# Preactivated Laplace convolution: PSUM seeded with x by ScalarE, rows of three padded streams, channel sums on TensorE

### Which function is being tuned?

```python
def _gn(v, G=32, eps=1e-5):
    g = v.reshape(B_, G, C_ // G, H_, W_)
    m = jnp.mean(g, axis=(2, 3, 4), keepdims=True)
    s = jnp.var(g, axis=(2, 3, 4), keepdims=True)
    return ((g - m) / jnp.sqrt(s + eps)).reshape(v.shape)

def _L0_conv_ref(x, merge_w, merge_b):
    # lap = [[0,-1,0],[-1,4,-1],[0,-1,0]] for each channel, padding 1
    edges = conv_depthwise(x, lap)
    y = conv_1x1(x + edges, merge_w)
    return y + merge_b[None, :, None, None]

x = x + _L0_conv_ref(_gn(x), L0_conv_merge_w, L0_conv_merge_b)
```

### What was edited?

The kernel is written anew. The host packs x into DRAM so that a row in SBUF is three padded streams of 130 columns (390 elements a partition), zeros in the pads and one row of its neighbour half above or below; a load is one DMA of 8 rows (128 partitions of 8 x 390 f32; 9 rows for the first and last chunk of an image), a store another, and the host unpacks. The ring holds 99 rows; 12 chunks are asked for ahead, each later load waits for a store to land. The mean is added to the pads by VectorE. The stencil's three VectorE instructions work on whole flat rows, pads included; VectorE also copies the carried row of q, and does the algebra of mean, deviation and weights, which GpSimd and ScalarE did in part. ScalarE copies x into PSUM ("seed") ahead of the matmuls of a pair of 4 rows a stream, which add to it; the identity matmul and VectorE's eviction are gone, and ScalarE evicts all three streams. The sums of channels 0 to 127 are taken by TensorE with a 0/1 matrix of 32 columns; ScalarE takes all squares and the sums of channels 128 to 191, each pair of 4 rows followed by one statistics step of the next image, four steps early. There are two PSUM buffers (pairs), two z and one q.

```diff
+SUB = 8
+SUBS = HALF // SUB
+PAIR = SUB // 2
+TILE = PAIR * W
+NSUB = B * SUBS
+AHEAD = 12
+STEPS = 2 * SUBS
+EARLY = 4
+SUMS_AT = (0, 2, 4, 5, 7, 8, 10, 11)
...
         @block.sync
+            def load(g):
+                img, c = divmod(g, SUBS)
+                first, last = chunk_rows(c)
+                a, b = (first + 1) * P * ROW, (last + 1) * P * ROW
+                sp.dma_start(flat(img, first, last - first),
+                             x[img, a:b].rearrange("(p n) -> p n", p=P)).then_inc(loaded[g % AHEAD], 16)
...
+            for g in range(NSUB):
+                img, s = divmod(g, SUBS)
+                sp.wait_ge(evacuated, 2 * (g + 1))
+                sp.dma_start(out[g], flat(img, SUB * s, SUB)).then_inc(stored, 16)
+                after = [k for k in (g + AHEAD - 1, g + AHEAD)
+                         if k < NSUB and k >= AHEAD and (k % SUBS < 3) == (k == g + AHEAD - 1)]
+                if after:
+                    sp.wait_ge(stored, 16 * (g + 1))
+                    for k in after:
+                        load(k)
...
         @block.scalar
+            def statistics(img, k):
+                c, kind = divmod(k, 2)
+                landed(act, SUBS * img + c)
...
+                if kind == 0:
+                    op = act.activation(unused[:, 0:2 * n].rearrange("p (t r c) -> p t r c", t=2, c=W),
+                                        rows[:, 0:2], ACT.Square, accum_out=mine[:, 0])
+                else:
+                    op = act.activation(unused[:, 2 * n:3 * n].rearrange("p (r c) -> p r c", c=W),
+                                        rows[:, 2], ACT.Square, accum_out=mine[:, 2])
+                    if img > 0:
+                        op = act.activation(unused[:, 3 * n:4 * n].rearrange("p (r c) -> p r c", c=W),
+                                            rows[:, 2], ACT.Identity, accum_out=mine[:, 1])
...
+            def seed(p):
...
+                if p > 1:
+                    act.wait_ge(evacuated, p - 1)
+                rows = data(img, SUB * s + PAIR * h, PAIR)
+                act.copy(ps[:, p % 2, :, :].rearrange("p t (r c) -> p t r c", c=W), rows).then_inc(seeded, 1)
+
+            def evacuate(p):
...
+                act.wait_ge(mixed_a, p + 1)
...
+                act.activation(rows[:, 0:2], ps[:, p % 2, 0:2, :].rearrange("p t (r c) -> p t r c", c=W),
+                               ACT.Identity, bias=bias[:, img % 2, 0:1])
+                act.wait_ge(mixed_b, p + 1)
+                act.activation(rows[:, 2], ps[:, p % 2, 2, :].rearrange("p (r c) -> p r c", c=W),
+                               ACT.Identity, bias=bias[:, img % 2, 1:2]).then_inc(evacuated, 1)
...
+            for p in range(2 * NSUB):
+                img, j = divmod(p, 2 * SUBS)
+                evacuate(p)
+                if p + 2 < 2 * NSUB:
+                    seed(p + 2)
+                after, k = divmod(j + EARLY, STEPS)
+                if img + 1 + after < B:
+                    statistics(img + 1 + after, k)
+                if j == 12 and img + 1 < B:
+                    deviation(img + 1)
...
         @block.vector
+            def neighbour_sum(g):
+                n = SUB * ROW
+                dve.wait_ge(q_ready, g + 1)
+                if g > 1:
+                    dve.wait_ge(mixed_b, 2 * (g - 1))
+                dve.tensor_tensor(z[:, g % 2, 1:n - 1], q[:, 1:n - 1], q[:, ROW + 2:ROW + n],
+                                  ALU.add).then_inc(s_ready, 1)
...
+            for g in range(NSUB):
+                img, s = divmod(g, SUBS)
+                neighbour_sum(g)
+                if s == 0:
+                    stencil(g)
+                    carry(g)
+                    total_bias(img)
+                    neighbours(g + 1)
+                elif s < SUBS - 1:
+                    carry(g)
+                    neighbours(g + 1)
+                    stencil(g)
+                elif img + 1 < B:
+                    reduce_sums(img + 1)
+                    stencil(g)
+                    means_and_first_pads(img + 1)
+                    neighbours(g + 1)
+                    scales(img + 1)
+                    other_pads(img + 1)
                 else:
+                    stencil(g)
...
         @block.tensor
+            def sum_channels(img, c):
...
+                for t in range(2):
+                    for h in range(2):
+                        n = 2 * t + h
+                        op = pe.matmul(xsum[SEL * n:SEL * (n + 1), :], const[:, CONST_SEL],
+                                       data(img, SUB * c + PAIR * h, PAIR)[:, t],
+                                       start=c == 0, stop=c == SUBS - 1)
...
+            def mix(p):
...
+                pe.wait_ge(seeded, p + 1)
+                pe.matmul(top, w_aa, zt[:, 0], start=False, stop=False, skip_group_check=True)
+                pe.matmul(bottom, w_aa, zt[:, 1], start=False, stop=False, skip_group_check=True)
+                pe.matmul(top, w_ba[0:CB, :], zt[0:CB, 2], start=False, stop=True, skip_group_check=True)
+                pe.matmul(bottom, w_ba[CB:P, :], zt[CB:P, 2], start=False, stop=True,
+                          skip_group_check=True).then_inc(mixed_a, 1)
+                pe.matmul(both, w_bb, zt[:, 2], start=False, stop=False, skip_group_check=True)
+                pe.matmul(both[0:CB, :], w_ab, zt[:, 0], start=False, stop=True, skip_group_check=True)
+                pe.matmul(both[CB:P, :], w_ab, zt[:, 1], start=False, stop=True,
+                          skip_group_check=True).then_inc(mixed_b, 1)
...
+            for p in range(2 * NSUB):
+                img, j = divmod(p, 2 * SUBS)
+                if j == 0:
+                    mean_through_weights(img)
+                mix(p)
+                if img + 1 < B:
+                    if j in SUMS_AT:
+                        sum_channels(img + 1, SUMS_AT.index(j))
+                    if j == 12:
                         group_averages(img + 1)
```

More of the change, by code:

```diff
@@ L29, with chunk_rows, conv_preact_kernel @@
 STREAMS = 3
[L30 to L58, removed]
+BLOCK = W + 2
+ROW = STREAMS * BLOCK
+IMAGE_ROWS = HALF + 2
+RING = IMAGE_ROWS + IMAGE_ROWS // 2
+PERIOD = 2 * RING // IMAGE_ROWS
+SUB = 8
[4 more added lines that the diff above has]
+AHEAD = 12
+SEL = 32
+MIX = C + CA + P
+CONST_W, CONST_SA, CONST_AA, CONST_BA, CONST_SAB, CONST_AB, CONST_BB = (
+    slice(0, MIX), *(slice(MIX + P * n, MIX + P * (n + 1)) for n in range(6)))
+CONST_SEL = slice(MIX + 6 * P, MIX + 6 * P + SEL)
+CONST_BIAS = slice(MIX + 6 * P + SEL, MIX + 6 * P + SEL + 2)
+CONSTS = MIX + 6 * P + SEL + 2
+STEPS = 2 * SUBS
+EARLY = 4
+SUMS_AT = (0, 2, 4, 5, 7, 8, 10, 11)
+def chunk_rows(c):
+    first = 8 * c - (1 if c == 0 else 0)
+    last = 8 * c + SUB + (1 if c == SUBS - 1 else 0)
+    return first, last
+def conv_preact_kernel(nc: bass.Bass, x, consts, out):
     with ExitStack() as ctx:
@@ L68, in sem @@
             return ctx.enter_context(nc.semaphore(name))
[L70 to L93, removed]
+        ring = sb("ring", [P, RING * ROW])
+        q = sb("q", [P, (SUB + 1) * ROW])
+        z = sb("z", [P, 2, SUB * ROW])
+        unused = sb("unused", [P, 4 * SUB * W], U8)
+        const = sb("const", [P, CONSTS])
+        wts = sb("wts", [P, 2, MIX])
+        bias = sb("bias", [P, 2, 2])
+        partials = sb("partials", [P, 2, 3, SUBS])
+        sums = sb("sums", [P, 4])
+        mean = sb("mean", [P, 2])
+        pairs = sb("pairs", [P, 9, 2])
+        neg_excess, neg_var, std, rstd0, rstd_sq, newton, newton_factor, rstd, mean_rstd = (
+            pairs[:, n, :] for n in range(9))
+        ps = pb("ps", [P, 2, STREAMS, TILE])
+        xsum = pb("xsum", [P, TILE])
+        small = pb("small", [P, TILE])
         group_stats = small[:, 0:4].rearrange("p (g s) -> p g s", g=2)
@@ L97, in conv_preact_kernel @@
         consts_loaded = sem("consts_loaded")
-        constants_ready = sem("constants_ready")
-        loaded = [sem(f"loaded{k}") for k in range(STEPS)]
-        first_loaded = [sem(f"first_loaded{t}") for t in range(2)]
+        loaded = [sem(f"loaded{k}") for k in range(AHEAD)]
         stored = sem("stored")
-        partial_ready = sem("partial_ready")
+        bits_set = sem("bits_set")
+        seeded = sem("seeded")
+        mixed_a = sem("mixed_a")
+        mixed_b = sem("mixed_b")
+        evacuated = sem("evacuated")
+        statistics_ready = sem("statistics_ready")
+        first_sums_ready = sem("first_sums_ready")
+        xsum_ready = sem("xsum_ready")
         sums_ready = sem("sums_ready")
@@ L125, in conv_preact_kernel @@
+        q_ready = sem("q_ready")
+        carried = sem("carried")
         s_ready = sem("s_ready")
-        s_a_ready = sem("s_a_ready")
         z_ready = sem("z_ready")
[L128 to L159, removed]
+        ring_rows = ring[:, :].rearrange("p (r c) -> p r c", c=ROW)
@@ new lines, in at, with flat, data, landed @@
+        def at(img, r):
+            return (IMAGE_ROWS * img + r + 1) % RING
```

(227 more changed lines are left out.)

382 lines of the change are left out of this document (112 added, 270 removed).

### Where does the old version spend its time?

How to read it: one execution, slowest core, us unless ns; L and a number is a source line. 1 busy time by engine, 2 the same in 40 slices (tenths; PEclk the granted TensorE clock), 3 DMA queues, 4 the chain that set the end, 5 groups by cost and what they waited for, 6 DMA issues and landing times.

```text
span 1665.4 us, 16993 instructions
## 1 busy us (share of the span) xinstructions
PE 1556.7 (93%) x4448; PEld 508.2 (31%) x4448; DVE 1600.0 (96%) x966; ACT 1001.4 (60%) x1322; POOL 387.4 (23%) x423
## 2 busy tenths in 40 slices
PE   0499999999999999999999999999999999999998
PEld 0133323333333333333333333333333333333322
DVE  5799999999999999999999999999999999999996
ACT  4476674748657476674747657475674648667311
POOL 0303114232221312114231221322114230231320
PEclk9999999999999999999999999999999999999999
DMA  9667778878777777868868777777878868777334
GB/s 315 206 222 259 265 241 274 273 236 274 260 250 273 261 256 255 272 238 274 274 236 275 258 253 272 258 261 252 269 243 273 273 238 275 255 262 267 127 114 151
DMA packets 84046, 415.93 MB, mean 250 GB/s; under 512 B 9920, under 2 KB 10304, under 8 KB 59456
## 3 DMA queue, kind: packets, MB, share of 16 engines
q1 hardware_dynamic: 84032, 415.77, 74.5%
HBM read 214.40 MB, written 201.33 MB: 250 GB/s over the span
## 4 chain that ended last, share of the span: by engine, by line
PE 40%; DVE 31%; issue 19%; ACT 5%; DMA 2%; DVEq 1%; SPq 1%; POOL 1%; ACTq 0%; POOLq 0%
DVE z L481 10%; DVE q L468 7%; PE m L607 7%; DVE ring L500 7%; PE m L609 7%; PE m L592 6%; PE m L594 6%; DVE z L490 6%; PE m L608 6%; PE m L593 5%; ACT unused L328 3%; DMA ring<-x_dram 2%; ACT q L375 1%; DVEq L468 1%; PE small L578 0%
## 5 line engine op out<-in xcount | busy, mean ns | idle before, releaser
L328 ACT ACTIVATE unused<-ring 128x2048 uint8 (+1 forms) x372 | 708.6, 1905 | 67.5 <-DMA ring<-x_dram 46.5
L481 DVE TENSOR_TENSOR z<-q 128x2048 f32<-128x2048 f32 (+1 forms) x256 | 437.5, 1749 | 27.3 <-POOL q L285 27.0
L490 DVE SCALAR_TENSOR_TENSOR z<-ring,z 128x2048 f32<-128x2048 f32 (+1 forms) x256 | 437.2, 1747 | 0.0
L468 DVE TENSOR_TENSOR q<-ring 128x2032 f32 (+3 forms) x256 | 433.9, 1735 | 0.0
L284 POOL TENSOR_TENSOR q<-ring,mean 128x24 f32<-128x24 f32 (+1 forms) x128 | 192.4, 1503 | 950.2 <-ACT q L375 945.3
L383 ACT ACTIVATE ring<-m,bias 128x512 f32 (+1 forms) x256 | 173.9, 683 | 252.5 <-PE m L610 252.1
L592 PE MATMUL m<-z,wts 128*128 128x512 f32 x512 | 287.3, 643 | 22.9 <-DVE ring L500 22.5
L500 DVE SCALAR_TENSOR_TENSOR ring<-m,bias,ring 128x2048 f32 (+1 forms) x128 | 299.7, 2341 | 8.9 <-PE m L595 8.9
L607 PE MATMUL m<-z,wts 128*128 128x512 f32 x512 | 290.0, 648 | 0.0
L594 PE MATMUL m<-z,wts 64*128 64x512 f32 x512 | 287.6, 641 | 0.0
L595 PE MATMUL m<-z,wts 64*128 64x512 f32 x512 | 287.5, 641 | 0.0
(11 more groups left out here) (63 smaller groups left out, 590.2 us busy)
## 6 DMA issues: line engine op xcount, KB each, us to landing
out_dram<-ring SPq DMA_DIRECT2D x128, 1024.0 KB, 4.6
ring<-x_dram SPq DMA_DIRECT2D x32, 2176.0 KB, 8.6
out_dram<-ring SPq DMA_DIRECT2D x256, 256.0 KB, 4.8
ring<-x_dram SPq DMA_DIRECT2D x96, 544.0 KB, 10.3
ring<-x_dram SPq DMA_DIRECT2D x32, 1088.0 KB, 5.0
ring<-x_dram SPq DMA_DIRECT2D x16, 1152.0 KB, 7.8
ring<-x_dram SPq DMA_DIRECT2D x16, 1024.0 KB, 7.4
ring<-x_dram SPq DMA_DIRECT2D x16, 576.0 KB, 11.5
```

What stands on the lines that cost most here:

```text
L328: act.activation(unused[:, :], slot(img, k, RING * kind)[:, t, 1:1 + SLOT_ROWS, :].rearrange("p r c -> p (r c)"), ACT.Square if kind else ...
L468: dve.tensor_tensor(q[:, t, 1:SUB_ROWS + 1, 1:W], x9[:, t, 0:SUB_ROWS, 1:W], x9[:, t, 1:SUB_ROWS + 1, 0:W - 1], ALU.add).then_inc(ready, 1)
L481: dve.tensor_tensor(zs[:, t, :, :], q[:, t, 0:SUB_ROWS, 0:W], q[:, t, 1:SUB_ROWS + 1, 1:QW], ALU.add).then_inc(ready, 1)
L490: op = dve.scalar_tensor_tensor(out=zs, in0=here[:, t, :], scalar=5.0, in1=zs, op0=ALU.mult, op1=ALU.subtract)
```

### How fast was the old version?

| | before |
|---|---|
| time, median of 3 runs (lowest to highest) | 1667.36 us (1666.93 to 1669.1) |
| profiled execution, first to last instruction | 1665.4 us |
| TensorE matmuls, busy | 1556.7 us, 93% |
| VectorE (DVE), busy | 1600.0 us, 96% |
| ScalarE (ACT), busy | 1001.4 us, 60% |
| GpSimd (POOL), busy | 387.4 us, 23% |
| DMA moved | 415.93 MB, mean 250 GB/s |
| chain that ended last, by engine | PE 40%, DVE 31%, issue 19%, ACT 5% |

### Faster or slower?

New time over old: 1.0084, so slower.

| | before | after |
|---|---|---|
| time, median (lowest to highest) | 1667.37 us (1666.93 to 1669.1, 4 runs) | 1682.63 us (1675.32 to 1684.97, 4 runs) |
| ratio to before, 95% interval | | 1.0084 (1.0062 to 1.0105) |
| first eviction starts at | 75.9 us | 71.5 us |
| an image, images 0 to 13 | 99.8 us | 101.9 us |
| image 14; image 15 with the last store | 99.8; 92.7 us | 92.3; 93.1 us |

The kernel became slower by 0.8%. An image is the distance between the starts of two images' first evictions, read from the timeline of the profiled execution; the four lines add up to its span (after: 71.5 + 14 x 101.9 + 92.3 + 93.1 = 1683). The slow part is the steady one: 14 images with 2.1 us more each, 29 us, of which the shorter start and image 14, in which ScalarE waits for one load in place of three, return 12.

The account below looks back on a forecast made before the run. VectorE bounds the kernel before; ScalarE, with its load waits, was to be tightest after. Start 62 us, 14 images at 104 (1456), last two 95 and 86, last store 10: 1709, say 1700 us, range 1580 to 1750.

Parts of the forecast that it names:

- the sum of an image, 104 us: Steady images: ScalarE's own 89 us plus 5 us lost three times waiting for loads, about 104 us an image.
- ScalarE's pair of 5.55 us: ScalarE's work per pair: seed 1.5, evictions 1.75, statistics 2.3, so 5.55 us, 89 an image.
- TensorE below at 87: TensorE loses one matmul of six, gains channel sums: about 87 us an image if these run side by side.
- the start was put 9 us too early: Time before the steady images, for loads and first statistics: about 62 us.
- the last two images: Final images, with fewer or no statistics: 95 and 86 us, and 10 for the last store.
- The direction: Whole kernel slower by 2%; chance of slower by over 0.2% put at 0.60.
- VectorE's extra work between images hides behind it: Between images, VectorE's extra work is covered by ScalarE's about 104 us an image.
- The strongest way to be faster: Loads land before ScalarE asks, long-row transfers being quicker: about 1570 us; faster by over 0.2% given 0.35.
- VectorE's 94 us an image: VectorE after the change: about 10.7 us a sub-block plus some 9 an image for pads and algebra, 94.

### Why was the prediction right in direction and wrong in size?

**The main cause of the slowdown** is that ScalarE, which executes in order, waits three times an image for a load that is issued only once the store of the sub-block before has landed. The trace of the changed kernel has 42 such waits, 214 us. With statistics that read a chunk already there, and every engine's work the same, the kernel took 1621.5 us in place of 1682.6: faster than before by 2.8% in place of slower by 0.8%. The prediction had named this wait, its place (pairs 12, 14 and 0) and its length: 12.5 us from eviction to landing, 5 us lost. Measured were 12.2, 11.6 and 13.3 us in one image and 5.1 us on average.

The waits are not the only change that had to be there. With them left in, and TensorE's channel sums taken over one row in four, the kernel took 1645.3 us, 1.3% faster than before. So the slowdown needs both, the waits (61 us) and the channel sums on TensorE (some 37 us for three quarters of them).

**The step that failed is the sum of an image, 104 us:** ScalarE's pair of 5.55 us, 89 an image, with 15 us of waits laid on it, and TensorE below at 87. The forecast was 1700 us, 33 us slower; measured were 15 us slower, and 101.9 us an image. The waits were right: 214.0 / 14 = 15.3 us. ScalarE's own work was mis-sized. A pair in which it waits for nothing takes 5.07 or 5.28 us in turn, 5.18 on average, 83 an image, as the starts of its first evictions (L216) show:

```profile
799.82 1.10 ACT L216 ACTIVATE ring<-ps,bias 128x1024 f32<-128x1024 f32 x1
...
802.97 1.93 ACT L190 ACTIVATE unused<-ring 128x2048 uint8<-128x2048 f32 x1
804.80 0.19 ACT L190 ACTIVATION_READ_ACCUMULATOR unused<-ring 128x1 f32 x1
804.89 1.11 ACT L216 ACTIVATE ring<-ps,bias 128x1024 f32<-128x1024 f32 x1
...
810.17 1.11 ACT L216 ACTIVATE ring<-ps,bias 128x1024 f32<-128x1024 f32 x1
```

Neighbouring instructions overlap: an eviction of 1.10 us that began at 864.99 was followed by the next at 865.99, and the read of an accumulator at 804.80 began 0.1 us before its activation had ended. A sum of mean durations counts that 0.1 us at most of the joints between a pair's five or seven instructions. "ScalarE: Activation LUTs" of the Trainium skill says that back-to-back ACTIVATEs overlap by about 93 ns (section "What ACT_TABLE_LOAD costs"). The trace agrees, with 0.10 us. Some 4 us an image, which the sum had at nothing, were waits of ScalarE for matmuls: 83, 15.3 and 4 make the measured 101.9, but for rounding.

Nor is ScalarE's work what the waits are to be laid on. With 91 us less of it in all, 6 an image, an image stayed at 102.0 us. TensorE, put at 87, was busy for 94.4 us an image in the changed kernel and stood for 7.5, of which 7.2 for seeds: less than half of the 15.3 us reached the engine that works most.

Over 14 images, 104 in place of 101.9 is 30 us too much; the start was put 9 us too early (first matmuls of the pairs at 66.6, first eviction at 71.5, against 62), and the last two images 6 us too long. That sums to 1683 in place of 1709. The kernel before was put a little low, at 12.3 us a sub-block and 98 us an image: 1600.0 us over 128 is 12.5, and an image measured 99.8.

**The direction was in part luck.** ScalarE's measured 83 and 15.3 us alone make 98 us an image, less than the 99.8 of the kernel before, so the same sum with the right size would have come to about 1630 us, a faster kernel. The 6 us too much on ScalarE stood in for the waits for TensorE that the sum left out.

**"VectorE's extra work between images hides behind it"** held in the changed kernel: VectorE waits 129 us for matmuls there, TensorE only 16.2 us for z, and the chain that ended last gives VectorE 5%.

**The strongest way to be faster was mis-priced.** The prediction said that if loads landed before ScalarE asks, VectorE's 94 us an image would set the pace, for about 1570 us. They did not (a store took 5.2 us and a load 6.5, 11.7 in all against the 12.5 that it estimated). With the waits taken away an image took 97.1 us, and TensorE, not VectorE, was next to set the pace: 16 pairs at 5.07 us (81), eight channel sums at 1.0 (8), the small matmuls for averages and bias (2.5), and some 5.5 us at the border of two images, where z comes late. The prediction had 87 for TensorE, without that border. With the waits gone and three quarters of the channel sums left out the kernel took 1547.5 us and 92.2 us an image, so VectorE's figure, 94, was near; it only was not next in line.

**Where the expected gain went.** VectorE became shorter by 175 us and the time longer by 15. TensorE hardly became shorter, 1556.7 to 1519.8 us: without the identity matmul a pair became 0.8 us shorter (5.9 to 5.07 us from start to start, some 210 us in 256 pairs), and the channel sums took back 8 us an image, 128 in all. Most of the rest went to 20 pairs that ran slower behind an idle time, 35 us together, and to matmuls of the start (8.3 us) that the kernel before did not have. And ScalarE, with 313 us more work, became an engine whose waits others feel: seeds stand behind statistics in its order, so a wait for a later image's load holds up the matmuls of the present one. That the amount of work is not the matter was seen when ScalarE did 91 us less of it: 1683.8 us.

**Why the waits are worth 61 us and not 214.** One pair is always seeded ahead, so TensorE goes on for up to 5 us: in one image ScalarE's three waits of 15.8 us left TensorE idle for 8.4, and over the whole trace TensorE stood 102.5 us for seeds. And without the waits other ones take their place: TensorE idles 3.2 us for z at each border of two images, and stands 59.3 us for z in all in place of 16.2, and ScalarE waits 241 us for matmuls. So TensorE stands 59 us less for seeds and z together, while it is busy as long, 1519.8 us with the waits and 1517.2 without, slower pairs included (20 pairs and 35 us, 16 pairs and 36 us). That accounts for the 61 us.

Asking for the loads one pair later (three steps early) also ended the waits, but the kernel took 1687.8 us: the sums of the next image came a pair later, VectorE stood 7.0 us for them at each border with the image's last stencil behind, and 105 us in all. Whether another order of VectorE's work, or a ring with room for one more chunk, keeps the 61 us was not tried.

### What carries over to other kernels?

Before a store and a reload are put in series, count from the eviction to the landing (here 12 us) and compare it with when an in-order engine asks for the data; an engine that both prepares the next step and reads ahead stops the present work when the read-ahead comes late. When such a wait is priced, take its shadow off: find what the other engines would need anyway (here 97 us an image against 101.9), or 214 us of waits look like 214 us of time. How long the engine that works most stands for it (here 102.5 us) is a nearer bound, but what it will wait for instead comes off that too. Sum an engine's cost from the distances between starts on the timeline, not from mean durations.

### What did the hardware show?

TensorE's granted clock after an idle stretch. The windows of the kernel after, round two of its idle times (window, length, busy us and count of each engine, then the clock, DMA share and GB/s):

```profile
880.00:884.00 4.00, 1.32 (x10) 0.33 (x3) 3.83 (x3) 3.91 (x6) 0.00 (x0) 1.00 0.36 150
895.25:900.30 5.05, 0.01 (x1) 0.00 (x0) 4.38 (x2) 4.96 (x6) 0.00 (x0) 0.94 0.37 156
900.30:904.50 4.20, 4.18 (x6) 1.65 (x8) 0.00 (x0) 4.11 (x7) 0.00 (x0) 0.50 0.68 285
908.40:913.40 5.00, 5.00 (x14) 1.40 (x14) 4.71 (x3) 4.91 (x8) 0.00 (x0) 1.00 0.87 364
```

After 2.68 us without a matmul the clock stayed at 1.00 (2.4 GHz). After 5.06 us it stood at 0.50 (1.2 GHz), and the next pair took 8.0 us in place of 5.07: the stall cost 2.9 us more than its length. The length of the idle time alone does not decide it. In the same trace the clock was 1.00 at 679.7 behind 3.67 us without a matmul, and 0.50 at 1275.4 behind 2.15 us, where the pair took 1.5 us longer. In the kernel without the waits an idle time of 3.2 us at a border was followed by 0.55 and a pair of 6.7 us; seven of its borders ended so, and seven others, as long, in a pair of about 8.0 us. "TensorE: Matmul & The Clock Gate" of the Trainium skill (section "HAM oscillation — how this bites in real kernels") describes a kernel in which the matmuls behind every wait for a DMA start cold. Here that is so behind the longest of the image's three waits and not behind the other two.

Loads with no stores beside them were fast: in the start, VectorE's sums of one chunk followed each other at 20.63, 24.39 and 28.16 us, released by the loads, so 1.6 MB landed every 3.77 us, 424 GB/s (three streams of 390 f32 by 8 rows, 12,480 bytes a partition).

The four matmuls of 32 columns of weights, each into its own 32 partitions of PSUM, ran at once: the eight matmul records of one chunk's channel sums (four matmuls, 512 columns of data each) took 1.08 us together, as much as the two records of a single matmul of 512 columns with 128 columns of weights (1.13 us).
